# Softmax attention's prologue: two projections ahead of the second half's transpositions

**Trace summary.** How to read it: one execution, slowest core, us unless ns; L and a number is a source line. 1 busy time by engine, 2 the same in 40 slices (tenths; PEclk the granted TensorE clock), 3 DMA queues, 4 the chain that set the end, 5 groups by cost and what they waited for, 6 DMA issues and landing times. The chain is left out here.

```text
span 331.3 us, 5807 instructions; the slowest of 8 cores (326.6 to 331.3 us)
## 1 busy us (share of the span) xinstructions
PE 298.3 (90%) x1956; PEld 224.3 (68%) x1956; DVE 232.9 (70%) x603; ACT 162.8 (49%) x337; POOL 55.7 (17%) x73
## 2 busy tenths in 40 slices
PE   7687997999999994877999999999999976899994
PEld 3463584999999982544667666666666543799993
DVE  3558966887778766398988787898960355488782
ACT  2137951333333324488657767676678430234331
POOL 0400026222333000108001103000000003433200
PEclk9799555899999999699999999999999969599998
DMA  7981002010104000003000200200000000311500
GB/s 187 316 303 43 24 8 48 11 25 26 23 18 24 10 2 0 0 1 66 1 0 2 63 2 2 48 19 2 0 2 0 3 32 16 40 19 26 24 2 32
DMA packets 4125, 12.15 MB, mean 37 GB/s; under 512 B 1057, under 2 KB 1698, under 8 KB 3842
## 3 DMA queue, kind: packets, MB, share of 16 engines
q1 hardware_dynamic: 2882, 9.30, 9.6%
q0 software_dynamic: 1216, 2.49, 6.0%
HBM read 9.16 MB, written 1.05 MB: 31 GB/s over the span
## 5 line engine op out<-in xcount | busy, mean ns | idle before, releaser
L1168 DVE TENSOR_REDUCE s_row_max<-s_bank 128x1 f32<-128x512 f32 x128 | 80.6, 683 | 14.0 <-PE s_bank L1297 13.9
L1107 ACT ACTIVATE s_prob<-s_bank 128x512 f32<-128x512 f32 x128 | 69.0, 607 | 30.4 <-PE s_bank L1325 29.7
L1325 PE MATMUL s_bank<-s_q_st,k_pad 128*128 128x256 f32 x256 | 55.2, 305 | 0.8 <-ACT s_whole L1094 0.6
L1325 PEld LDWEIGHTS s_bank<-s_q_st,k_pad 128*128 128x128 f32 x256 | 42.9, 189 | 18.1 <-ACT s_prob L1107 8.9
L1297 PE MATMUL s_bank<-k_pad,s_q_st 128*128 128x512 f32 x128 | 52.4, 422 | 1.9 <-DVE s_row_max L1168 1.5
L593 POOL DMA_INDIRECT f_x_slot<-x_rows,f_x_index x38 | 36.7, 965 | 100.8 <-ACT f_y_parts L633 53.9
L743 DVE COPY f_turned<-f_bank 128x512 f32<-128x512 f32 (+2 forms) x44 | 27.2, 618 | 28.8 <-PE f_bank L832 26.8
L818 PE MATMUL f_bank<-w_high,f_x_parts 128*128 x152 | 40.7, 352 | 1.2 <-issue 0.7
L621 ACT ACTIVATE hid<-f_bank 128x352 f32<-128x352 f32 x38 | 17.6, 464 | 42.2 <-PE f_bank L818 42.0
L851 PE MATMUL f_bank<-f_spread,f_y_parts 128*128 128x512 f32 (+1 forms) x152 | 37.8, 370 | 0.5 <-DVE f_y_parts L757 0.5
L1338 PE MATMUL s_bank<-s_prob,v_all 128*32 128x256 f32 x512 | 34.3, 385 | 0.4 <-ACT s_prob L1107 0.4
(11 more groups left out here) (158 smaller groups left out, 375.3 us busy)
## 6 DMA issues: line engine op xcount, KB each, us to landing
w_in<-in_w_in SPq DMA_DIRECT2D x2, 1408.0 KB, 13.5
w_out<-in_w_out SPq DMA_DIRECT2D x2, 768.0 KB
k_pad<-s_k_st SPq DMA_DIRECT2D x12, 128.0 KB, 2.4
pack_b<-in_pack_b SPq DMA_DIRECT2D x1, 777.0 KB
f_x_slot<-x_rows,f_x_index POOLq DMA_INDIRECT x38, 2.9
x<-in_x SPq DMA_DIRECT2D x2, 256.0 KB, 4.6
x_rows<-xn SPq DMA_DIRECT2D x2, 256.0 KB, 3.2
pack_first<-in_pack_first SPq DMA_DIRECT2D x1, 320.0 KB, 4.2
```

What stands on the lines that cost most here:

```text
L1107: nc.scalar.activation(prob[n % (2 * GH)][:].rearrange("p a q -> p (a q)"), e_bank(n)[:], ACT.Exp, scale=SCALE).then_inc(exp_done, 1)
L1168: nc.vector.reduce_max(row_max[u % 2][:, t, h, half:half + 1], p_s[n % RING][:], AX_X).then_inc(max_done, 1)
L1325: last = nc.tensor.matmul(e_bank(n)[:, a * UQ:(a + 1) * UQ], k_pad[g % 2][h][:, first:first + P], q_st[g][:, at:at + UQ], start=True, stop ...
```

**Starting point.**

| | before |
|---|---|
| time, median of 3 (lowest to highest) | 332.94 us (332.31 to 333.28) |
| profiled execution, its own time | 333.07 us |
| span of the slowest core (all cores) | 331.3 us (326.6 to 331.3) |
| PE busy | 298.3 us (90%) |
| DVE busy | 232.9 us (70%) |
| ACT busy | 162.8 us (49%) |
| POOL busy | 55.7 us (17%) |

**Computes.**

```python
def _L0_attn_b_ref(x, Wq, bq, Wk, bk, Wv, bv, Wo, bo):
    def proj(W, b):
        return (x @ W + b).reshape(B, T, H, d).transpose(0, 2, 1, 3)
    q = proj(Wq, bq); k = proj(Wk, bk); v = proj(Wv, bv)
    scores = jnp.einsum('bhtd,bhsd->bhts', q, k) * scale
    attn = jax.nn.softmax(scores, axis=-1)
    out = jnp.einsum('bhts,bhsd->bhtd', attn, v)
    return out.transpose(0, 2, 1, 3).reshape(B, T, C) @ Wo + bo
...
x = x + _L0_attn_b_ref(_layernorm(x, axis=-1), ...)
```

**Change tried.** On ScalarE the second copy of the transposed x moves from ahead of the low parts to behind the second one. On TensorE the second half's transpositions move from ahead of projection 0 to behind projection 1. Nothing is added or removed, and no wait is changed; both instruction lists are only put in another order.

```diff
@@ ScalarE @@
-            for u in range(2):
-                copy_xt(u)
+            copy_xt(0)
             for n in range(FIRST):
                 low_of(n)
                 if n == 1:
+                    copy_xt(1)
                     alone_of(0)
             copy_v(0)
             alone_of(1)
@@ TensorE @@
-            for u in range(2):
-                transposes(u)
+            transposes(0)
             for n in range(FIRST):
                 project(n)
+                if n == 1:
+                    transposes(1)
             for u in range(2):
                 values(u)
             for n in range(LEAD):
```

**After the run.** Run time went up by 0.66%.

| | before | after |
|---|---|---|
| time, median (number of executions, lowest to highest) | 333.0 us (8, 332.20 to 334.22) | 335.17 us (5, 334.47 to 335.67) |
| ratio to before, 95% interval | | 1.0066 (1.0043 to 1.0088) |
| profiled execution, its own time | 333.07 us | 335.12 us |
| span of the slowest core (all cores) | 331.3 us (326.6 to 331.3) | 333.3 us (330.2 to 333.3) |
| PE / DVE / ACT busy | 298.3 / 232.9 / 162.8 us | 299.8 / 232.9 / 163.0 us |

In five of the ten executions of the changed kernel, and in two of the ten of before, some cores were held at a lower clock and the time was 345 to 351 us; the table leaves these out, while the median of all ten, 341.23 us, mixes both kinds. The ratio is a loss of 0.0066 x 333 = 2.2 us.

The account below looks back on a forecast made before the run. The prediction took TensorE, at clock 0.50, as the limit where the change acts. First scores about 1.6 us later, with nothing taking it back, gave 332.9 + 1.6 = 334.5 us, 8 in 10 between 333.4 and 335.3.

Parts of the forecast that it names:

- Projection 0 gains little: TensorE, start of projection 0: begins near 135.35 instead of 135.70 us, a gain of about 0.35 us and no more.
- The delay of the first scores: TensorE before the first scores: projection 2 and values wait for the second copy; first scores about 1.6 us later.
- Nothing takes it back: After the first scores: second keys' stack moves from 143.85 to about 145.4 us, and the shift reaches the end.
- The sum: Whole kernel: 332.9 + 1.6 = 334.5 us, 8 in 10 between 333.4 and 335.3; slower by over 0.3% 0.76.
- a later rise: TensorE's clock, idle before projection 0: a later rise would add some tenths; no chance of its own.
- The other side: Slack behind first scores swallows the delay: 332.6 us, or 331.8 with better clock; chances within 0.3% 0.18, faster 0.06.

**Why the prediction was right about the direction and short in size.**

The main cause: the second half of the transposed x now reaches TensorE only behind projection 1. It is transposed there and copied behind ScalarE's second low part, and TensorE has nothing to do until the copy is made. In the trace of the changed kernel the copy ran from 139.40 to 139.99, TensorE waited 0.92 us for it, and projection 2 and both halves of the values, which had filled the time before the first scores, began only then; the first scores came at 9.4 us after the stage's first transposition instead of 7.9 on cores with the same clock. Putting half of the values, which don't need that copy, into the wait took 0.9 us off. The other 0.6 us of the order's price no experiment takes apart; it may be that the second transpositions, 0.60 us of work, no longer lie under the first copy.

The second cause: TensorE's clock, at 0.50 when the stage begins, rose 7.1 us into it on average instead of 4.9, since TensorE idles 0.69 us ahead of projection 0, where the second transpositions had stood. With two idle-filling matmuls there it rose at 4.0 us.

- **Projection 0 gains little (forecast 0.35 us).** Right in kind: it began 135.09 instead of 135.70, of which 0.1 us is an earlier beginning of the stage, so 0.5 us. The forecast allowed 0.22 us from the end of the copy to TensorE's start; it measured 0.05 us (135.04 to 135.09).
- **The delay of the first scores (forecast 1.6 us: 0.78 us of low part, 0.60 us of copy, then 2.5 us of work that used to run under them).** Right within 0.1 us: low part 0.78, copy 0.59, and 1.5 us on the core that the rows were read from; here too the hand-over from copy to TensorE took 0.05 us and not 0.2. But the low part is the smaller part of this wait: with the transpositions alone moved, and the copy ahead of both low parts, TensorE still waited 0.69 us for it.
- **Nothing takes it back (forecast: first maxima, second stack and first transposed scores move alike).** Right: the first maxima moved 1.4 us later on that core (141.93 to 143.29), the stretch from first scores to first transposed scores is 14.9 us on all cores, before and after, and from there to the last it is 102.4 to 102.5 us.
- **The sum (forecast 332.9 + 1.6 = 334.5 us, range 333.4 to 335.3).** This is the step that missed: the sum left out the clock. The prediction said in passing that a later rise "would instead add some tenths", and sized it at nothing in the sum. It measured about 0.7 us: the mean core loses 2.2 us up to the first scores, 1.5 of them at an equal clock. The kernel with the first wait filled gives the same split: its first scores come 0.5 us earlier for each microsecond by which the clock rises earlier (8.5 us at 3.2, 9.6 us at 5.4), so its mean of 8.9 us at a rise of 4.0 stands for 9.3 to 9.4 us at before's 4.9, and the changed kernel has 10.1. 1.5 + 0.7 = 2.2 us is the measured 0.0066 x 333; the median was 335.17 us against 333.0. One core was read, and it was one of those whose clock rose at the same moment in both traces, so the term did not show on it.
- **The other side (slack behind the first scores swallows the delay, 332.6 or 331.8 us).** It didn't happen; there is no slack there.

Each half of the change alone costs about the same: 1.0045 (1.0022 to 1.0067) with ScalarE's copy moved alone, where TensorE waits 1.35 us for it, and 1.0056 (1.0032 to 1.0079) with TensorE's transpositions moved alone. With the wait ahead of projection 0 and that ahead of projection 2 both filled, the reordered kernel took 1.0011 (0.9982 to 1.0040) of before: the two waits, with the late clock that comes of them, account for the loss within that interval, which still leaves room for the 0.6 us above.

On the clock: eight cores that run one program rose anywhere from 3.4 to 6.6 us into the stage in the kernel before. The Trainium skill, TensorE: Matmul & The Clock Gate, section "Part 1: The HAM clock gate (the "warmup" mystery)", says that activity releases the throttle and that the gate's observation runs free of the kernel, so that the moment varies from run to run; these rows agree. What this means for a forecast is that a short gap at the lower clock moves the rise by a different amount on each core, and the price is a mean over cores and executions.

What sorts the cores is how long before the stage's first transposition the clock had last fallen. Where that was 1.3 to 1.9 us, the clock rose at 5.0 to 5.5 us in every kernel, before and changed alike. Where it was 3.3 to 3.4 us, it rose at 3.5 us in the kernel before and at 6.8 to 6.9 us in the changed one (three cores in its two traces). Where it was 2.4 to 2.8 us, it rose at 4.4 us before and at 11.0 to 11.2 us changed (four cores); with the wait ahead of projection 0 filled, alone or together with the other, at 4.1 to 4.5 us (five cores). So at an equal start the waits delay the rise by nothing on some cores, by 3.3 us on others and by nearly 7 us on a third kind, and the mean depends also on how the cores happen to stand.

What stays open is the part of the second wait in the four rises at 11.0 to 11.2 us. With half of the values in that wait and the first wait left idle, the one core that started alike (the clock fallen 2.8 us earlier) rose at 7.4 us. That points to both waits together, but it is one core.

**What to carry to other kernels.**

Before moving work behind another engine's step, ask what stands behind it in its own engine's list. Here two projections were brought forward by 0.5 us, and projection 2 and all values were held back, so that the first scores came 1.4 to 1.5 us later. If such a wait can't be avoided, fill it with work that doesn't need what is waited for (half of the values here). And while TensorE is at its lower clock, work that looks merely early may be what brings the clock up; its removal costs twice, so read the clock of every core and not of the slowest alone.

**What the runs showed of the hardware that was not expected.**

- A gap of 0.69 us ahead of projection 0 moves the rise of the clock. Of 28 cores in traces of kernels with that gap left idle (the change twice, the change with half of the values ahead of projection 2, and four cores with the transpositions alone moved), 18 rose later than 6.4 us; of the 32 cores in traces with work in it (before, ScalarE's copy alone moved, the first wait filled, both waits filled), 2 did. Those 2 rose at 6.6 us, and 5 of the 18 at 6.5 to 6.7 us, so these 5 need not be the gap's.
- Transpositions take part like other matmuls in being sped up: on core 5 of the changed kernel four took 1.09 us at 0.50 and 0.60 us at 1.00, right behind the rise. The Trainium skill, TensorE: Matmul & The Clock Gate, section "Part 4: PE-mode transpose", says that the full clock doesn't engage for them; the trace differs, and the measurement decides. With eight transpositions in the first 2.3 us, core 6 of before rose at 3.4 us.
- A second fall of the clock, to 0.50 for 3.4 us, comes near the first transposed scores on some cores, 17.1 or 20.5 us after the rise. From 158 to 162 us core 5 of the changed kernel was granted 0.60 and core 4 1.00. TensorE had idled just before on both, 1.5 us for the row maxima and 0.61 us for ScalarE; on core 5 the two waits lie between 155.05 and 157.61, the clock fell at 158.84, and TensorE was busy 5.88 us of the 8 before that. The fall came on 2 of 8 cores before, 4 of 16 with the change, 8 of 8 with ScalarE's copy alone moved, 7 of 8 with the first wait filled, 5 of 8 with half of the values ahead of projection 2, 2 of 8 with both. Such a core takes 102.6 to 103.1 us from first to last transposed scores instead of 102.3. So an earlier rise can be partly given back later, and a gain of a few tenths in the prologue may not reach the time.
